# Moving factor sums between engines and splitting the bias addition in a cross-attention and factor-product kernel

**Profiler page.** The page is one execution under the profiler, slowest core; times in us unless marked ns, Lnnn a source line. Parts: engine busy times, 40 slices in busy tenths (PEclk is TensorE's granted clock), DMA queues, the critical chain, the costliest instruction groups (busy, mean ns, idle before and its releaser), DMA issues.

```text
span 211.6 us, 2238 instructions; the slowest of 8 cores (210.0 to 211.6 us)
## 1 busy us (share of the span) xinstructions
PE 112.8 (53%) x682; PEld 81.7 (39%) x682; DVE 161.1 (76%) x223; ACT 150.9 (71%) x238; POOL 125.5 (59%) x87
## 2 busy tenths in 40 slices
PE   5500033553610000000005999889999989899994
PEld 2100022532500000000004777445445778688883
DVE  0356679999999989989967999486999999551111
ACT  2399999999999808997958888398979792500000
POOL 1233485976965004999699819999997978000000
PEclk9999999999999999999999999999999999999999
DMA  4999999999999999999999999699991197711111
GB/s 128 248 331 308 347 317 336 333 352 334 327 347 339 339 327 356 325 350 341 259 307 336 341 342 311 237 240 328 322 350 71 23 193 139 197 50 51 53 50 50
DMA packets 17840, 54.68 MB, mean 258 GB/s; under 512 B 9378, under 2 KB 11426, under 8 KB 11812
## 3 DMA queue, kind: packets, MB, share of 16 engines
q1 hardware_dynamic: 17828, 54.54, 80.6%
HBM read 50.34 MB, written 2.10 MB: 248 GB/s over the span
## 4 chain that ended last, share of the span: by engine, by line
PE 33%; DMA 22%; DVE 22%; ACT 11%; issue 10%; SPq 1%; POOL 1%; ACTq 0%; DVEq 0%
PE ps_f L1009 15%; DMA f_hi<-fac 10%; DMA ctxo<-c_own 9%; DVE cmx L711 8%; PE ps_att L938 8%; PE ps_f L944 8%; ACT f_hi L552 4%; DMA xo<-x_own 3%; DVE sqm L716 3%; ACT ps_att L563 3%; PE ps_t L899 2%; ACT ps_f L563 1%; DVE dscr L835 1%; ACT xqT L658 1%; DVE xnT L739 1%
## 5 line engine op out<-in xcount | busy, mean ns | idle before, releaser
L1009 PE MATMUL ps_f<-f_hi,xnT 128*128 128x256 f16 x256 | 42.7, 273 | 1.6 <-issue 1.5
L899 PE MATMUL ps_t<-ident,nbuf 128*128 128x128 f32 x96 | 19.8, 375 | 35.9 <-POOL nbuf L467 24.2
L1009 PE MATMUL ps_f<-f_lo,xnT 128*128 128x256 f16 x128 | 34.9, 273 | 0.0
L899 PEld LDWEIGHTS ps_t<-ident,nbuf 128*128 128x128 f32 x96 | 16.1, 196 | 41.6 <-POOL nbuf L467 31.8
L716 DVE TENSOR_REDUCE sqm<-ps_att 128x1 f32<-128x1024 f32 x22 | 26.3, 1218 | 5.3 <-ACT ps_att L563 5.3
L938 PE MATMUL ps_att<-wq,xqT 128*128 128x512 bf16 x128 | 29.5, 379 | 1.3 <-DVE xo L808 1.3
L924 PE MATMUL ps_t<-ident,sc 128*128 128x128 f32 x4 | 1.5, 373 | 51.7 <-DVE sc L744 33.3
L1009 PEld LDWEIGHTS ps_f<-f_hi,xnT 128*128 128x128 f16 x256 | 25.0, 98 | 5.4 <-issue 2.3
L881 DVE SCALAR_TENSOR_TENSOR xo<-ps_f,sc,xo 128x256 f32<-128x256 f32 x16 | 7.7, 481 | 17.5 <-PE ps_f L1009 17.5
L924 PEld LDWEIGHTS ps_t<-ident,sc 128*128 128x128 f32 x4 | 0.6, 159 | 52.7 <-issue 51.5
L483 POOL TENSOR_TENSOR xo<-xo,dscr 128x1024 f32<-128x1024 f32 x8 | 18.9, 2363 | 0.1
(11 more groups left out here) (137 smaller groups left out, 338.9 us busy)
## 6 DMA issues: line engine op xcount, KB each, us to landing
stage<-x_rest SPq DMA_DIRECT2D x8, 1024.0 KB, 17.9
stage<-c_rest SPq DMA_DIRECT2D x8, 1024.0 KB, 14.6
stage<-fac SPq DMA_DIRECT2D x8, 1024.0 KB, 19.2
ctxo<-fac SPq DMA_DIRECT2D x6, 1024.0 KB, 12.4
xo<-x_own SPq DMA_DIRECT2D x4, 1024.0 KB, 11.8
ctxo<-c_own SPq DMA_DIRECT2D x4, 1024.0 KB, 22.3
wq<-x_rest SPq DMA_DIRECT2D x4, 1024.0 KB, 24.0
wq<-c_rest SPq DMA_DIRECT2D x3, 1024.0 KB, 14.8
```

The lines of the kernel that those rows point to most:

```text
L899: last = pe.transpose(dst[:, k * P:(k + 1) * P], src[:, k * P:(k + 1) * P], ident[:, :])
L1009: last = pe.matmul(dst, nT[:, t, s, k * P:(k + 1) * P], ff[:, cb, k, :], start=(k == 0 and i == 0), stop=(k == KT - 1 and i == len(parts) ...
```

**Timings so far.**

- Time, median of 3 runs: 213.4 us (213.38 to 213.51)
- The profiled execution's own time; its span on the slowest core: 213.38 us; 211.6 us
- Spans of the 8 cores: 210.0 to 211.6 us
- Busy: PE, DVE, ACT, POOL: 112.8, 161.1, 150.9, 125.5 us
- Granted TensorE clock, mean over the cores: 0.998 to 1.0
- First matmul of the factor sums (start): 113.56 us
- `product.2` (start): 138.04 us
- `product.7`; `second.00` (starts): 159.98; 163.43 us
- Maximum of the second half of factor sums on TensorE (start): 181.99 us
- End of the last matmul: 208.9 us

**Computes.**

```python
def _fp8_quant_dequant(x):
    amax = jnp.max(jnp.abs(x))
    scale = FP8_E4M3_MAX / jnp.maximum(amax, EPS)
    q = jnp.clip(x * scale, -FP8_E4M3_MAX, FP8_E4M3_MAX).astype(jnp.float8_e4m3fn)
    return q.astype(jnp.float32) / scale

def _L0_xattn_ref(input, weight, bias):
    out = jnp.einsum('bmk,bkn->bmn', _fp8_quant_dequant(input), _fp8_quant_dequant(weight))
    return out + bias

def _L0_ffn_ref(x, factors, bias):               # factors: [8, 1024, 1024]
    mixed = jnp.einsum('btd,rde->bte', x, factors)
    return mixed / math.sqrt(rank) + bias

# x, ctx_2048: [4, 1024, 1024]; mask: [4, 1, 1024]
x = x + _L0_xattn_ref(_layernorm(x), ctx_2048, mask_Bx1xS2_ff0)
x = x + _L0_ffn_ref(_layernorm(x), L0_ffn_factors, L0_ffn_bias)
```

**Patch.** Unit 3 of the factor sums goes from TensorE (`suma.3`, `sumb.3`) to VectorE (`ranks.3`), behind the last quantised half; it waits until units 0 to 2 are summed. Units 13 and 14 go from VectorE's reduction to GpSimd's three folds, and the middle fold of unit 12 from VectorE to GpSimd. GpSimd adds the bias in pieces of 128 x 256: that of the first column half behind the result (the store waits for it), that of the second half ahead of the result, as before. All engines get new orders.

```diff
 SCALAR_ORDER = """
...
-    ... square.0 bound.00 norm.0 square.1 high.0
-    norm.1 square.2 high.1 bound.01 norm.2 square.3 high.2 square.4 norm.3 fhigh.00 fhigh.01 square.5 high.3
-    high.4 square.6 norm.4 high.5 norm.5 high.6 square.7 norm.6 bound.10 high.7 norm.7 bound.11 fhigh.10
-    fhigh.11
+    ... square.0 square.1 norm.0 high.0 norm.1
+    square.2 bound.00 high.1 bound.01 norm.2 square.3 high.2 square.4 norm.3 fhigh.00 fhigh.01 square.5 high.3
+    square.6 high.4 norm.4 high.5 norm.5 square.7 high.6 norm.6 high.7 norm.7 bound.10 bound.11 fhigh.10
+    fhigh.11
 VECTOR_ORDER = """
...
-    ctx.3 peak.29 peak.30 peak.31 xtop.0 ctx.4 xmax.0 xscale.0 ctx.5 ctx.6 ctx.7 ctx.8 ctx.9 ctx.10 roundtop.x4
+    ctx.3 peak.29 peak.30 peak.31 xtop.0 xmax.0 xscale.0 ctx.4 ctx.5 ctx.6 roundend.x4 ctx.7 ctx.8 lessend.x4
...
-    lessend.c6 roundtop.c7 roundend.c7 lesstop.c7 lessend.c7 add.0 add.1 inverse.0 ranks.7 add.2 inverse.1 low.0
-    inverse.2 add.3 low.1 ftop.0 add.4 inverse.3 low.2 inverse.4 fscale.0 add.5 flow.00 flow.01 add.6 inverse.5
-    low.3 ranks.13 low.4 inverse.6 add.7 result.00 low.5 result.01 twos.12 inverse.7 low.6 result.02 ranks.14
-    low.7 result.03 ranks.15 result.04 ftop.1 result.05 fscale.1 flow.10 result.07 flow.11 result.06 result.15
-    result.13 result.11 result.10 result.16 result.14 result.17 result.12
+    lessend.c6 roundtop.c7 roundend.c7 lesstop.c7 lessend.c7 add.0 add.1 inverse.0 ranks.3 inverse.1 add.2 low.0
+    ranks.7 inverse.2 add.3 low.1 ftop.0 add.4 inverse.3 low.2 inverse.4 fscale.0 add.5 flow.00 add.6 flow.01
+    inverse.5 low.3 add.7 low.4 inverse.6 result.00 low.5 result.01 inverse.7 low.6 result.02 low.7 result.03
+    ranks.15 result.04 ftop.1 fscale.1 result.05 flow.10 flow.11 result.07 result.06 result.15 result.13
+    result.11 result.10 result.16 result.14 result.17 result.12
 POOL_ORDER = """
...
-    round.x0 less.x0 round.x1 less.x1 round.x2 less.x2 round.x3 less.x3 round.x5 round.x6 mask.5 less.x5 less.x6
-    mask.6 fours.4 twos.4 fours.5 twos.5 fours.6 twos.6 round.x7 fours.8 ones.4 ones.5 ones.6 bias.0 twos.8
-    fours.9 less.x7 bias.1 twos.9 fours.10 twos.10 bias.2 ones.10 ones.9 way.1 fours.11 mask.7 twos.11 ones.11
-    ones.8 fours.12 ones.12 bias.3 bias.4 bias.5 bias.6 bias.7 way.2 way.3
+    mask.1 xn.5 xn.6 fold.21 fold.23 mask.2 fold.25 xn.7 fold.27 fold.29 mask.4 fold.31 mask.3 floor.x0 round.x0
+    less.x0 round.x1 less.x1 round.x2 round.x3 less.x2 less.x3 mask.5 round.x5 round.x6 less.x5 mask.6 mask.7
+    less.x6 fours.4 twos.4 fours.5 ones.4 twos.5 fours.6 ones.5 twos.6 round.x7 ones.6 fours.8 fours.9 twos.8
+    fours.10 twos.9 twos.10 ones.10 ones.9 fours.11 twos.11 ones.11 less.x7 fours.12 way.1 fours.13 fours.14
+    twos.14 bias.15 bias.00 bias.13 twos.13 ones.14 ones.13 ones.8 bias.01 bias.11 twos.12 bias.02 ones.12
+    bias.10 bias.03 bias.16 bias.04 bias.14 way.2 bias.05 way.3 bias.17 bias.07 bias.12 bias.06
 TENSOR_ORDER = """
...
-    chunkend.0 suma.1 chunktop.0 chunkend.1 chunktop.1 sumb.1 chunkend.2 suma.2 sumb.2 chunktop.2 suma.3
-    chunkend.3 chunkend.4 chunkend.5 chunktop.3 sumb.3 chunktop.4 chunktop.5 chunktop.6 chunkend.6 chunktop.7
-    chunkend.7 product.2 turn.0 product.3 turn.1 product.4 turn.2 product.5 fmax.0 product.6 turn.3 product.7
+    chunkend.0 suma.1 chunktop.0 chunkend.1 chunktop.1 sumb.1 chunktop.2 chunkend.2 suma.2 chunktop.3 chunkend.3
+    sumb.2 chunktop.4 chunkend.4 chunktop.5 chunkend.5 chunktop.6 chunkend.6 chunktop.7 chunkend.7 product.2
+    turn.0 product.3 turn.1 product.4 turn.2 product.5 fmax.0 product.6 turn.3 product.7 second.00 second.01
...
 SYNC_ORDER = """
-    load.14 load.15 flip.4 store.0 flip.5 flip.6 flip.7 store.1 store.2 store.3 store.4 store.5 store.6 store.7
+    load.14 load.15 flip.4 flip.5 flip.6 flip.7 store.0 store.1 store.2 store.3 store.4 store.5 store.6 store.7
...
             def store(g):
                 cb, t = FFN_SEQ[g]
-                sp.wait_ge(res_done, g + 1)
+                if cb == 0:
+                    sp.wait_ge(biased[0], BIAS_SEQ[0].index(t) + 1)
+                else:
+                    sp.wait_ge(res_done, g + 1)
                 sp.dma_start(out[t, cb], xo[:, t, cb * BW:(cb + 1) * BW]).then_inc(out_done, 16)
...
-            def add_bias(t):
-
-                po.wait_ge(bias_kept, 1)
-                po.wait_ge(n_done, t + 1)
-                if t >= TURNED:
+            def add_bias(cb, t):
+
+                if cb == 0:
+                    po.wait_ge(res_done, FFN_SEQ.index((0, t)) + 1)
+                else:
+                    po.wait_ge(bias_kept, 1)
+                    po.wait_ge(n_done, t + 1)
                     po.wait_ge(hi_done, t + 1)
-                po.tensor_tensor(xo[:, t, 0:OWN], xo[:, t, 0:OWN], biasb[:, :], ALU.add).then_inc(biased, 1)
+                own = slice(cb * BW, (cb + 1) * BW)
+                po.tensor_tensor(xo[:, t, own], xo[:, t, own], biasb[:, own], ALU.add).then_inc(biased[cb], 1)
...
                 if f >= PE_F:
                     for free in unit_free(f):
                         dve.wait_ge(*free)
+                else:
+                    dve.wait_ge(f_summed, len(SUMS_PE))
                 dve.tensor_reduce(unit_sum(f), f_slot(f)[0].rearrange("p (n r) -> p n r", r=RANK), AX_X, ALU.add) \
                     .then_inc(f_done, 1)
...
             def result(cb, t):
                 g = FFN_SEQ.index((cb, t))
-                dve.wait_ge(biased, t + 1)
+                if cb == 1:
+                    dve.wait_ge(biased[1], BIAS_SEQ[1].index(t) + 1)
                 dve.wait_ge(ffn_done, g + 1)
```

More of the change, by code:

```diff
@@ L73 @@
 SCALAR_ORDER = """
[L74 to L78, removed]
@@ L79 @@
-    above.x2 offsettop.x4 floor.x2 offsetend.x4 offset.x3 above.x3 scale.x5 offset.x5 scale.x6 offset.x6
-    floor.x3 above.x5 above.x6 floor.x5 scale.x7 floor.x6 offset.x7 offsetend.c0 scaleend.c0 offsettop.c0
+    sum.0 sum.1 dev.0 dev.1 sum.2 dev.2 sum.3 sum.4 dev.3 sum.5 dev.4 dev.5 sum.6 sum.7 dev.6 dev.7 sum.8 sd.0
+    sum.9 dev.8 dev.9 sum.10 sum.11 sum.12 dev.10 dev.11 sum.13 sum.14 dev.12 dev.13 sum.15 sum.16 dev.14 sum.17
+    dev.15 dev.16 dev.17 sum.18 sum.19 sum.20 dev.18 dev.19 dev.20 sum.21 sum.22 dev.21 sum.23 sum.24 dev.22
@@ L81 @@
+    dev.23 dev.24 sum.25 sum.26 dev.25 dev.26 sum.27 sum.28 dev.27 dev.28 sum.29 sum.30 dev.29 sum.31 dev.30
+    dev.31 sroot.0 scale.x0 offset.x0 scale.x4 scale.x1 offsetend.x4 scale.x2 offset.x1 above.x1 floor.x1
+    offsettop.x4 scale.x3 offset.x2 scale.x5 scale.x6 above.x2 floor.x2 offset.x3 above.x3 floor.x3 scale.x7
+    offset.x5 offset.x6 above.x5 floor.x5 offset.x7 above.x6 floor.x6 offsetend.c0 scaleend.c0 offsettop.c0
     scaletop.c0 scale.c1 offsetend.c1 offsettop.c1 scale.c2 offsetend.c2 offsettop.c2 scale.c3 offsettop.c3
@@ L82 @@
     offsetend.c3 scale.c4 offsettop.c4 offsetend.c4 scale.c5 offsettop.c5 offsetend.c5 scale.c6 offsettop.c6
-    offsetend.c6 scale.c7 offsettop.c7 offsetend.c7 above.x7 floor.x7 square.0 bound.00 norm.0 square.1 high.0
-    norm.1 square.2 high.1 bound.01 norm.2 square.3 high.2 square.4 norm.3 fhigh.00 fhigh.01 square.5 high.3
-    high.4 square.6 norm.4 high.5 norm.5 high.6 square.7 norm.6 bound.10 high.7 norm.7 bound.11 fhigh.10
+    offsetend.c6 scale.c7 offsettop.c7 offsetend.c7 above.x7 floor.x7 square.0 square.1 norm.0 high.0 norm.1
@@ L88 @@
 VECTOR_ORDER = """
-    keep.0 keep.1 peak.0 peak.1 peak.2 peak.3 peak.4 peak.5 peak.6 root.0 peak.7 peak.8 take.0 peak.9 ctx.0
-    peak.10 take.1 peak.11 peak.12 take.2 peak.13 peak.14 take.3 peak.15 peak.16 take.4 peak.17 ctx.1 take.5
-    peak.18 peak.19 peak.20 take.6 peak.21 peak.22 peak.23 ctx.2 take.7 peak.24 peak.25 peak.26 peak.27 peak.28
-    ctx.3 peak.29 peak.30 peak.31 xtop.0 ctx.4 xmax.0 xscale.0 ctx.5 ctx.6 ctx.7 ctx.8 ctx.9 ctx.10 roundtop.x4
-    ctx.11 roundend.x4 ctx.12 lessend.x4 ctx.13 lesstop.x4 ctx.14 ctx.15 ctx.16 ctx.17 ctop.0 cscale.0 alpha.0
+    keep.0 keep.1 peak.0 peak.1 peak.2 peak.3 peak.4 peak.5 peak.6 peak.7 root.0 peak.8 peak.9 take.0 ctx.0
+    peak.10 take.1 peak.11 peak.12 take.2 peak.13 peak.14 take.3 peak.15 peak.16 peak.17 take.4 ctx.1 peak.18
+    take.5 peak.19 peak.20 peak.21 take.6 peak.22 ctx.2 peak.23 peak.24 peak.25 take.7 peak.26 peak.27 peak.28
+    ctx.3 peak.29 peak.30 peak.31 xtop.0 xmax.0 xscale.0 ctx.4 ctx.5 ctx.6 roundend.x4 ctx.7 ctx.8 lessend.x4
+    roundtop.x4 ctx.9 ctx.10 ctx.11 ctx.12 ctx.13 lesstop.x4 ctx.14 ctx.15 ctx.16 ctx.17 ctop.0 cscale.0 alpha.0
     roundend.c0 lessend.c0 roundtop.c0 lesstop.c0 roundend.c1 roundtop.c1 lessend.c1 lesstop.c1 roundend.c2
@@ L102 @@
+    result.11 result.10 result.16 result.14 result.17 result.12
 """
 POOL_ORDER = """
-    fold.1 fold.3 fold.5 fold.7 fold.9 fold.11 xn.0 fold.13 xn.1 xn.2 fold.15 mask.0 xn.3 fold.17 mask.1 xn.4
-    xn.5 fold.19 fold.21 fold.23 xn.6 mask.2 xn.7 fold.25 fold.27 mask.4 fold.29 fold.31 floor.x0 mask.3
```

(25 more changed lines are left out.)

**Effect.** Change in run time: -0.69%.

The changed kernel takes 211.93 us (median; 211.25 to 212.04) against 213.39 us for the kernel before on the same chip: the ratio is 0.9931, 95% interval 0.9908 to 0.9954, so it is faster by 1.0 to 2.0 us. On a second chip it takes 209.62 us against 210.86 us, ratio 0.9934 (0.9910 to 0.9959). Ratios and intervals leave out the few executions (two of seven of the changed kernel on the second chip) in which the cores of one die or both took longer at a lower granted clock. The prediction was 211.5 us.

The account below looks back on a forecast made before the run. It took TensorE as the limit during quantising, then GpSimd's serial queue to the maximum, near 180.2 instead of 181.99 us; ten gapless products follow, so the end moves about 1.9 us: 211.5 us, range 210.1 to 213.3.

Parts of the forecast that it names:

- Removing unit 3 from TensorE brings the first addition forward by 2.1 us, of which 1 us is kept: Quantising stage: unit 3 leaves TensorE 3.45 us, last chunk ends 2.1 us earlier; VectorE's 2.3 us for unit 3 leaves about 1.
- one of two that matter: Quantising of c, where TensorE was called the limit: the first residual addition had waited 2.74 us for it.
- GpSimd's last subtraction for x7 holds the last product until the second-products start at 164.0, 0.6 us later than before: Before the second-products: subtraction behind four more folds, queue to about 160.4 us; start near 164.0 instead of 163.43.
- GpSimd's queue ends unit 12 at about 178.4 us and the maximum reaches TensorE at 180.2: Before the last ten products: GpSimd's queue sets the maximum, near 180.2 instead of 181.99 us; end moves about 1.9 us.
- The wait of 1.25 us before the third second-product goes: Among the second-products: VectorE loses two 2.3 us reductions and a fold, result additions come earlier, TensorE's 1.25 us wait disappears.
- Factor 11 or a bias piece may hold GpSimd's chain, the risk named: GpSimd's serial chain held 3 us more: maximum at 183.2, kernel 214.6 us; chance of slower 0.11.
- Forecast 1.9 us: Whole kernel: the end moves by about 1.9 us, through the earlier maximum and ten gapless products behind it.
- VectorE's relief: Second-products: units 13, 14 and unit 12's middle fold go to GpSimd; VectorE loses two 2.3 us reductions and a fold.
- the first stage's share: Quantising stage: about 1 us of the 2.1 us earlier chunk end was counted as kept at that point.

**Why the prediction was right, and which of its steps missed.**

**The main cause.** The gain comes from the reductions that left VectorE. With units 13, 14 and the middle fold of unit 12 put back on VectorE and nothing else undone, the kernel took 1.0079 times the kernel before (213.45 us against 211.69 on that chip), where the changed kernel takes 0.9931 and 0.9934 on two chips. With unit 3 alone put back on TensorE, the kernel took 0.9954 (0.9917 to 0.9991) beside 0.9934 (0.9910 to 0.9959) for the changed kernel on the same chip: unit 3's move is most likely worth 0.4 us, and the runs do not tell it from nothing. With all of units 3 and 12 to 14 back and only the new orders and bias pieces left, it took 1.0073: these cost 1.5 us by themselves, and taking units 12 to 14 off VectorE brings 1.0073 less 0.9954, 1.2% or 2.5 us, against that.

The cost of the new orders lies for the most part in one meeting. VectorE's second low factor part (the low float16 part of the first half's factor sums) now comes beside GpSimd's first fold of unit 12, and where it stands behind that fold it is held up. I measure from the start of GpSimd's first fold of unit 4 to the event that the last ten products wait for, TensorE's spread of the second half's factor maximum, a small matmul. The kernel before needs 55.8 us at the least. With the new orders and the reductions on VectorE it is 55.9 us on the three cores (of 16, two kernels) where the low part is ahead of the fold, and 58.2 to 58.6 on the others. With the reductions gone it is 54.1 us ahead, on three cores of 16, and 55.06 on most of the others. So the moved reductions bring 1.8 us on cores of the one kind and 3.1 on those of the other, and the held-up low part costs 2.3 us with them and 0.9 without.

**What set the end before and after.** In the kernel before that spread started 45.38 us (to 0.01) behind the first residual addition on every core of the first trace, so the addition, which waited for TensorE's late chunks, set it. But GpSimd was close behind: on the second chip the same kernel has 45.4 us on five cores, and on the three others 45.7 to 45.8, which lie 55.80 to 55.82 us behind the start of GpSimd's first fold of unit 4. On the first chip the distance from unit 4 was 55.9 to 57.2, so an earlier addition alone had 0.8 us in the mean to win there (an estimate: their mean, 56.6, less 55.8). In the changed kernel the spread comes 55.0 to 55.5 us behind unit 4 on 13 of 16 traced cores, and 54.1 on three. With unit 3 alone back on TensorE, one core's addition was so late that the spread came 43.49 us behind it, and still 55.09 behind unit 4: with the reductions off VectorE the way from the addition takes at least 1.9 us less than 45.38. So the time now hangs on when factors land and on GpSimd's queue, no longer on the addition. That is where the 2.18 us of the addition went: off the path.

**Removing unit 3 from TensorE brings the first addition forward by 2.1 us, of which 1 us is kept: the first right, the second not.** The addition came 2.18 us earlier on the slowest cores and 1.87 us in the mean. The prediction named this stage as one of two that matter; that part of the step failed. With unit 3 back on TensorE the maxima of the two kernels lie 0.07 us apart in the mean on one chip. Of the 1 us, 0.47 was left in the mean when the second-products began. VectorE's 2.3 us reduction of unit 3, GpSimd's late subtraction and the lower clock (both below) took the rest; how much each, the runs do not separate.

**GpSimd's last subtraction for x7 holds the last product until the second-products start at 164.0, 0.6 us later than before: the holding right, the time not.** GpSimd's queue from the first fold of unit 4 was forecast at 34.4 us and took 34.08 (124.82 to 158.90). It started 1.1 us earlier on the traced core, so the wait was only 0.26 us there; on core 5 it was 1.68:

```profile
159.22 3.63 PE L952 MATMUL ps_att<-wq,xqT 128*128 128x512 bf16 x16 [1.68 <-POOL xqT L509]
```

The second-products began at 162.45 us on core 0, not at 164.0, and 0.47 us earlier than before in the mean of the cores where 0.6 us later was forecast.

**GpSimd's queue ends unit 12 at about 178.4 us and the maximum reaches TensorE at 180.2: right as a time, and this step carried the sum; what releases it was only in part foreseen.** In the timeline of core 0:

```profile
176.97 0.72 POOL L529 TENSOR_TENSOR dscr<-stage 128x256 f32<-128x256 f32 x1
```

```profile
176.06 2.28 DVE L848 TENSOR_REDUCE dscr<-ctxo 128x256 f32<-128x2048 f32 x1
```

```profile
178.45 1.06 ACT L659 ACTIVATE f_hi<-dscr 128x1024 f16<-128x1024 f32 x1 [2.89 <-DVE dscr L848]
```

GpSimd ends unit 12 at 177.69, and VectorE's reduction of unit 15 ends 0.65 us later, at 178.34; ScalarE's bound, which the maximum is made from, starts behind that. The maximum came at 179.84. So on this core and 12 others of the 16 the last input is VectorE's, and what ties it to GpSimd's queue is the hold-up told next; on the three cores without a fold in the low part's way GpSimd's unit 12 is last, as forecast. From unit 4's first fold to the maximum I had 54.2 us; it is 55.06 on most cores. That 179.84 lies so near 180.2 is luck in part: unit 4 started 1.14 us earlier than on the core that the sum began from, and the stretch behind it took 0.8 us longer.

**A stretched low part, not foreseen.** The 0.8 us longer stretch has a name. VectorE's second low factor part reads two operands from SBUF. Core 0 first, where it met GpSimd's first fold of unit 12, then core 5, where it began before that fold:

```profile
158.87 2.35 POOL L515 TENSOR_TENSOR stage<-stage 128x1024 f32<-128x1024 f32 x1
```

```profile
159.48 2.82 DVE L886 SCALAR_TENSOR_TENSOR f_lo<-f_lo,sc,f_hi 128x1024 f16<-128x1024 f32 x1
```

```profile
156.82 2.35 POOL L509 TENSOR_TENSOR xqT<-dscr,xnT 128x1024 bf16<-128x1024 f32 x1
159.12 5.65 POOL L515 TENSOR_TENSOR stage<-stage 128x1024 f32<-128x1024 f32 x2
```

```profile
158.33 1.92 DVE L886 SCALAR_TENSOR_TENSOR f_lo<-f_lo,sc,f_hi 128x1024 f16<-128x1024 f32 x1
```

It took 2.82 us on core 0 in place of 1.28, and ended 1.08 us behind the fold's end at 161.22. GpSimd's next fold, which waits for that low part, started 1.16 us late on this core and on 11 others of the 16:

```profile
162.38 2.35 POOL L515 TENSOR_TENSOR stage<-stage 128x1024 f32<-128x1024 f32 x1 [1.16 <-DVE f_lo L886]
```

On core 5 the low part waited only for the subtraction that ended at 159.17, ended at 160.25, again 1.08 us later, and held the next fold up in its turn: the two folds took 5.65 us instead of 4.7. There the maximum came 54.1 us behind unit 4 instead of 55.1. With GpSimd told to wait until that low part was done, it took 1.28 us on six of eight cores; that shows the fold as the cause. The wait won nothing: on the two cores of that kernel that kept the full clock the maximum came 55.21 and 55.07 us behind unit 4, next to 55.06 without it, since GpSimd stood 1.16 and 1.31 us ahead of the fold in place of 1.16 behind it; on the others it came from 0.2 us earlier to 0.9 us later. In the kernel with all moved sums back the same low part decided more: the maximum came 58.2 us or more behind unit 4 on the cores where it stood behind the fold, 55.88 on the one where it was ahead. The first low factor part, with one operand in PSUM, took 1.29 us while GpSimd's subtraction ran. The Trainium skill, page "SBUF — State Buffer", section "Who interferes with whom", says that a VectorE instruction with two SBUF inputs contends with a GpSimd instruction that reads SBUF, that such contention is an exclusive lock, and that issue order decides who blocks. The traces agree in both directions: 2.82 us for 1.28 where the low part was behind the fold, 5.65 us for 4.7 where the folds were behind the low part.

**A lower clock, not foreseen and mostly off the path.** With less to do while c is quantised, TensorE stood idle between chunks, and the granted clock fell from 1.00 to 0.50 (1.2 GHz) on four of eight cores. With unit 3 back on TensorE it stayed at 1.00 there on all eight cores, on two chips. Windows of core 0 (stretch, its length, busy time and instructions of PE, PEld, DVE, ACT and POOL, granted clock, DMA share, GB/s):

```profile
132.00:134.00 2.00, 0.68 (x3) 0.20 (x4) 1.86 (x4) 1.97 (x2) 2.00 (x2) 1.00 0.71 283
134.00:136.00 2.00, 0.65 (x3) 0.16 (x4) 1.57 (x3) 0.43 (x2) 2.00 (x3) 0.82 0.49 135
136.00:138.00 2.00, 2.00 (x6) 0.65 (x5) 1.50 (x6) 1.97 (x4) 2.00 (x2) 0.50 1.02 426
```

The next product took 5.00 us in place of 3.61 and the first turn came 0.7 to 1.7 us later than on the cores with a full clock. At the maximum little of it is left: on the second chip a core with the lower clock has it 55.02 us behind unit 4 and one without 55.07, and with unread matmuls put into the idle stretch (on a third chip) a core at full clock had it 55.08 us behind. The exception is core 3 of the first chip, where unit 4 started early and the turn came last: there the low part began only at 161.03 us, behind the end of the fold, GpSimd waited 1.64 us for it in place of 1.16, and the maximum came 55.52 us behind unit 4. In the kernel whose GpSimd waits ahead of the fold, the clock costs more: the three cores with the latest turn had the maximum 55.67 to 55.93 us behind unit 4. The Trainium skill, page "TensorE: Matmul & The Clock Gate", section "What's actually happening", has the clock follow TensorE's recent activity between 1.2 and 2.4 GHz; the idle stretch before the fall agrees.

**The wait of 1.25 us before the third second-product goes: right in direction.** It is 0.50 us on core 0 and gone on the three cores whose low part came ahead of the fold. With the reductions back on VectorE it is 2.38 to 2.49 us on five cores, but 0.19 on the two whose low part came ahead. So the held-up low part makes most of this wait under the new orders, and the relief alone does not account for it. **Factor 11 or a bias piece may hold GpSimd's chain, the risk named: it did not.** Between unit 4's first fold and the end of unit 12 GpSimd's only idle piece over 0.25 us, on any of the 16 cores, is the one before the fold that waits for the low part. TensorE's last ten products run 26.49 us without a gap, and GpSimd's pieces behind the results hold only stores.

**The size.** Forecast 1.9 us, measured 1.46 (1.0 to 2.0), and 1.24 by the medians on the second chip. The ground, VectorE's relief and GpSimd's queue, was right for the end; the first stage's share was not. The moved sums under the old orders were not tried, so what they would bring alone stays open.

**What to carry to other kernels.**

Ask of each freed microsecond which event the end hangs on: here a distance that is the same on most cores to 0.1 us (addition to maximum before, unit 4's first fold to maximum after) named the path better than any busy share. The cores that fall out of it show the next path, or a hold-up. Relief counts on the engine whose serial queue leads to the next stage, and an engine that takes over work becomes that queue. Where two engines can block each other at SBUF, find out which of them comes first on each core, and compare the two kinds: here that was worth 0.9 to 2.3 us. A wait that keeps the order helps only if the other queue would not have stood still anyway.

**What the runs showed of the hardware that was not expected.**

- VectorE's `scalar_tensor_tensor` with both tensors in SBUF (1.28 us alone) took up to 3.51 us beside GpSimd's `tensor_tensor`, by core and chance of the start; it ended 1.08 us behind the fold that ran, and delayed a fold by 0.95 us where it was first.
- Idle gaps of 1.35 us between bursts of four matmuls preceded a granted clock of 0.50 on four of eight cores of one execution, and not on the others with the same gaps. The product behind them took 1.3 to 2.2 us longer, and the second half's maximum came up to 0.5 us later in the changed kernel, on one core of 16.
- On one of three chips the granted clock fell to 0.81 to 0.86 on all cores of one die or both between about 170 and 188 us, in three of the four kernels traced there, and added 0.4 to 0.75 us in the mean from the maximum to the last result; one of these kernels on another chip kept 1.00 with TensorE as busy. What brings it about stays open.
